# Row moments of h from squares and ones columns instead of turned blocks, in a two-layer hypergraph convolution

### What is the reference?

```python
def hypergraph_conv(x, adj, W, b):
    H = (adj != 0).astype(x.dtype)
    w = adj.reshape(N, -1)[:, :C]                    # first row of adj
    xw = einsum('ncd,hd->nch', x, W)
    Dn = einsum('nce,ne->nc', H, w);  Dn = where(Dn > 0, 1.0 / Dn, 0.0)
    Be = H.sum(axis=1);               Be = where(Be > 0, 1.0 / Be, 0.0)
    m = Be[:, :, None] * einsum('nce,nch->neh', H, xw)
    return Dn[:, :, None] * einsum('nce,neh->nch', H, m) + b

h = relu(hypergraph_conv(x, adj, W1, b1))
h = layer_norm(h, gamma, beta)                       # over 512 features
y = hypergraph_conv(h, adj, W2, b2) + x
out = _layernorm(x + y)                              # over 256 features
```

### What was edited?

The row moments of h come without the turns of h. Two columns of ones behind W2' (258 columns in two of three products of `second`) give the sum of each row with the product itself. For the sum of squares ScalarE squares h^T, GpSimd adds the four blocks into one, TensorE turns this one block for each graph (`turn_squares`), and VectorE sums its rows. The high half of h is copied from SBUF, two blocks to an instruction, and so is the low half. at is one plain float32 product of H^T and the H^T weighed by B^-1 (`square_incidence`); its columns are scaled by D^-1 as it leaves PSUM, with D^-1 spread to all partitions by a store to memory and a load (`spread_d_inv`). adj is read and turned three groups ahead instead of two, and `make_u` is taken in two halves between the parts of `mix`. `second` keeps each graph in a PSUM bank of its own.

```diff
+        d_inv_rows = nc.dram_tensor("d_inv_rows", [2, P, G4], F32, kind="Internal").ap()
...
+            nc.gpsimd.memset(w2_hi[:, :, d_in:WIDE].bitcast(F32), 1.0)
...
+            def spread_d_inv(k, off):
+                g, p = grp(k, off), off % 2
+                wait(sp, d_inv_ready, g + 1)
+                sp.dma_start(d_inv_rows[p], d_inv[:, p]).then_inc(d_rows_out, 16)
+                wait(sp, d_rows_out, 16 * g)
+                sp.dma_start(d_inv_all[:, p], d_inv_rows[p].rearrange("i j -> (i j)").partition_broadcast(P)
+                             ).then_inc(d_all_in[p], 16)
...
+            def add_pair(k, off, i):
+                g = grp(k, off)
+                wait(pool, sq_ready, 2 * g + i + 1)
+                wait(pool, sq_all_ready, g)
+                nc.gpsimd.tensor_tensor(sq_pair[:, i], h_sq[:, 2 * i], h_sq[:, 2 * i + 1], ALU.add
+                                        ).then_inc(pair_ready, 1)
+            def add_squares(k, off):
+                g = grp(k, off)
+                wait(pool, pair_ready, 2 * g + 2)
+                wait(pool, sq_turned, g)
+                nc.gpsimd.tensor_tensor(sq_all[:, :], sq_pair[:, 0], sq_pair[:, 1], ALU.add
+                                        ).then_inc(sq_all_ready, 1)
...
             def iteration(k, off, first, last):
-                if not (last or before_last(k, off)):
-                    edge_columns(k, off + 2)
+                if not first:
+                    h_scale(k, off - 1, (0, 1))
+                residual(k, off, 0)
+                if exists(k, off + 3) and not first:
+                    edge_columns(k, off + 3)
                 if not first:
                     low_v(k, off - 1, 0)
                     low_v(k, off - 1, 1)
+                residual(k, off, 1)
+                add_pair(k, off, 0)
+                add_pair(k, off, 1)
+                add_squares(k, off)
+                if not first:
+                    z_scale(k, off - 1, (0, 1))
                 if not last:
-                    residual(k, off + 1, 0)
                     low_at(k, off + 1)
...
+                if first:
+                    edge_columns(k, off + 3)
...
             def h_block(k, off, hb):
                 g = grp(k, off)
                 wait(act, hid_done, HB * g + hb + 1)
                 if hb == 0:
...
+                    wait(act, h_lo_ready, 2 * g)
                 nc.scalar.activation(h_sb[:, hb], ps_hid[hb % 2][:, :], ACT.Relu, bias=b1_col[:, hb:hb + 1]
                                      ).then_inc(h_ready, 1)
-                nc.scalar.activation(h_hi[:, hb], ps_hid[hb % 2][:, :], ACT.Relu, bias=b1_col[:, hb:hb + 1]
-                                     ).then_inc(h_hi_ready, 1)
+            def h_high(k, off, i):
+                g, two = grp(k, off), slice(2 * i, 2 * i + 2)
+                wait(act, h_ready, HB * g + 2 * i + 2)
+                if i == 0:
+                    wait(act, v_done, G4 * g)
+                nc.scalar.activation(h_hi[:, two], h_sb[:, two], ACT.Copy).then_inc(h_hi_ready, 1)
+            def square(k, off, i):
+                g, two = grp(k, off), slice(2 * i, 2 * i + 2)
+                wait(act, pair_ready, 2 * (g - 1) + i + 1)
+                nc.scalar.activation(h_sq[:, two], h_sb[:, two], ACT.Square).then_inc(sq_ready, 1)
...
             def copy_inc_t(k, off):
                 g = grp(k, off)
...
+                wait(act, s_done, g - 1)
+                nc.scalar.activation(inc_t[:, off % 2], ps_adj[:, 0:256].bitcast(BF16), ACT.Copy
                                      ).then_inc(inc_t_ready, 1)
...
+            def iteration(k, off, first, last):
                 if first:
-                    copy_at_part(k, off + 1)
+                    first_iteration(k, off)
+                    return
+                h_block(k, off, 0)
+                h_block(k, off, 1)
+                v_high(k, off - 1, 0)
+                v_high(k, off - 1, 1)
+                h_high(k, off, 0)
+                h_block(k, off, 2)
+                square(k, off, 0)
+                h_block(k, off, 3)
+                h_high(k, off, 1)
+                if exists(k, off + 3):
+                    copy_inc_t_bf(k, off + 3)
+                square(k, off, 1)
+                if not last:
+                    u_high(k, off + 1)
+                if exists(k, off + 3):
+                    copy_inc_t(k, off + 3)
                 if not last:
                     at_high(k, off + 1)
...
+                normalise(k, off - 1)
...
+            def weigh_edges(k, off):
+                g, p = grp(k, off), off % 2
+                wait(dve, inv_ready, g + 1)
+                wait(dve, inc_t_ready, g + 1)
+                wait(dve, s_done, g - 1)
+                nc.vector.tensor_tensor(edge_inc[:, p], inc_t[:, p],
                                         inv[:, 0:G4].unsqueeze(2).broadcast_to([P, G4, P]), ALU.mult
...
+                                        ).then_inc(edge_inc_ready, 1)
+            def scale_at(k, off):
+                g, p = grp(k, off), off % 2
+                wait(dve, s_done, g + 1)
+                if isinstance(k, int) and g == 0:
+                    dve.wait_ge(d_copied, 1)
+                else:
+                    wait(dve, d_all_in[p], loads(k, off) - (16 if p == 0 else 0))
                 wait(dve, u_done, DB * g)
                 wait(dve, at_hi_ready, g)
                 wait(dve, at_lo_ready, g)
...
+                nc.vector.tensor_tensor(at_sb[:, :, :], ps_adj[:, :].rearrange("p (j i) -> p j i", i=P),
+                                        d_inv_all[:, p].rearrange("p (i j) -> p j i", j=G4), ALU.mult).then_inc(at_ready, 1)
...
+            def h_low(k, off, i):
+                g, two = grp(k, off), slice(2 * i, 2 * i + 2)
+                wait(dve, h_hi_ready, 2 * g + i + 1)
+                wait(dve, v_done, G4 * g)
+                nc.vector.tensor_tensor(h_lo[:, two], h_sb[:, two], h_hi[:, two].bitcast(F32),
                                         ALU.subtract).then_inc(h_lo_ready, 1)
...
+            def sum_squares(k, off):
+                g = grp(k, off)
+                wait(dve, sq_turned, g + 1)
+                nc.vector.tensor_reduce(q_sum[:, :], ps_adj[:, :].rearrange("p (j i) -> p j i", i=P),
+                                        AX.X, ALU.add).then_inc(q_summed, 1)
+            def h_variance(k, off, halves):
+                g, cols, n = grp(k, off), slice(2 * halves[0], 2 * halves[-1] + 2), len(halves)
+                done = 2 * g + halves[-1] + 1
+                wait(dve, v_done, G4 * g + 2 * halves[-1] + 2)
+                nc.vector.tensor_scalar(h_mean[:, cols], ps_v[:, cols, d_in], 1.0 / d_hid, None, ALU.mult
+                                        ).then_inc(h_mean_ready, n)
+                wait(dve, h_mean_ready, done)
+                nc.vector.scalar_tensor_tensor(mean_sq[:, cols], h_mean[:, cols], -1.0, h_mean[:, cols],
+                                               ALU.mult, ALU.mult).then_inc(mean_sq_ready, n)
+                wait(dve, mean_sq_ready, done)
+                wait(dve, q_summed, g + 1)
+                nc.vector.scalar_tensor_tensor(h_raw[:, cols], q_sum[:, cols], 1.0 / d_hid, mean_sq[:, cols],
+                                               ALU.mult, ALU.add).then_inc(h_raw_ready, n)
+                wait(dve, h_raw_ready, done)
+                nc.vector.tensor_scalar(h_var[:, cols], h_raw[:, cols], 0.0, LN_EPS, ALU.max, ALU.add
+                                        ).then_inc(h_var_ready, n)
...
+                    nc.vector.scalar_tensor_tensor(v_sb[:, b], ps_v[:, b, 0:d_in], h_rstd[:, b:b + 1], t_all[:, :],
+                                                   ALU.mult, ALU.add).then_inc(v_ready, 1)
...
             def iteration(k, off, first, last):
...
+                if first:
+                    first_iteration(k, off)
+                    return
+                h_variance(k, off - 1, (0, 1))
+                if exists(k, off + 2):
+                    inverses(k, off + 2)
+                v_rows(k, off - 1, 0)
+                v_rows(k, off - 1, 1)
+                if exists(k, off + 3):
+                    incidence(k, off + 3)
+                if not last:
+                    scale_at(k, off + 1)
                 h_low(k, off, 0)
...
+                z_rows(k, off - 1, 0)
+                z_moments(k, off - 1, 0)
                 h_low(k, off, 1)
...
+                z_rows(k, off - 1, 1)
+                z_moments(k, off - 1, 1)
+                z_variances(k, off - 1, 0)
+                z_variances(k, off - 1, 1)
                 if not last:
                     u_low(k, off + 1, 0)
...
+                    u_low(k, off + 1, 1)
+                if exists(k, off + 2):
+                    weigh_edges(k, off + 2)
+                z_shifts(k, off - 1)
+                sum_squares(k, off)
...
+            def square_incidence(k, off):
+                g, p = grp(k, off), off % 2
```

(197 more changed lines are left out.)

475 lines of the change are left out of this document (169 added, 306 removed).

### What did one profiled run look like?

One profiled execution on the slowest core, in us unless ns is written; L12 is line 12 of the kernel. 1 busy time (PEld: TensorE's weight loads), 2 busy tenths in 40 slices (PEclk: granted clock), 3 DMA queues, 4 the chain that ended last, 5 costly groups with the idle time before them and its releaser, 6 DMA issues.

```text
span 600.7 us, 15267 instructions
## 1 busy us (share of the span) xinstructions
PE 584.4 (97%) x4426; PEld 541.0 (90%) x4426; DVE 535.4 (89%) x1368; ACT 409.7 (68%) x804; POOL 375.6 (63%) x587
## 2 busy tenths in 40 slices
PE   7899999999999999999999999999999999999994
PEld 6689999999999999999999999999999999999993
DVE  3789998999999899998989999899999989999976
ACT  3457686667677667768666767766776866676761
POOL 3427666576666667666657666666766665766653
PEclk9799999999999999999999999999999999999997
DMA  8110323211232221222221122222122322112112
GB/s 238 55 54 2 89 87 89 86 37 52 87 87 87 87 59 41 74 87 87 87 87 34 53 87 87 87 87 62 33 79 87 87 87 87 36 52 70 37 36 70
DMA packets 52102, 43.89 MB, mean 73 GB/s; under 512 B 1652, under 2 KB 51576, under 8 KB 52088
## 3 DMA queue, kind: packets, MB, share of 16 engines
q1 hardware_dynamic: 52088, 43.72, 24.4%
HBM read 26.94 MB, written 16.78 MB: 73 GB/s over the span
## 4 chain that ended last, share of the span: by engine, by line
PE 93%; DVE 2%; issue 1%; ACT 1%; DMA 1%; POOL 0%; SPq 0%; POOLq 0%; DVEq 0%
PE bank L861 30%; PE bank L891 29%; PE bank L841 10%; PE bank L873 10%; PE bank L906 7%; PE bank L829 3%; PE bank L820 2%; PE bank L802 2%; DMA w_rows<-in_L_gnn_W 1%; PE bank L813 1%; PE bank L811 0%; PE bank L913 0%; PE bank L924 0%; PE bank L944 0%; DVE h_stats L616 0%
## 5 line engine op out<-in xcount | busy, mean ns | idle before, releaser
L363 POOL TENSOR_TENSOR v_lo<-v_sb,v_hi 128x512 fp32r<-128x512 f32 x62 | 87.6, 1414 | 127.6 <-ACT v_hi L471 124.9
L891 PE MATMUL bank<-w_hi,h_hi 128*128 128x256 f32 x512 | 145.8, 285 | 0.0
L891 PE MATMUL bank<-w_hi,h_lo 128*128 128x256 f32 x512 | 143.2, 280 | 0.0
L891 PE MATMUL bank<-w_lo,h_hi 128*128 128x256 f32 x512 | 143.1, 280 | 0.0
L430 ACT ACTIVATE h_sb<-bank,b_col 128x512 f32<-128x512 f32 x128 | 88.0, 688 | 68.2 <-PE bank L861 60.0
L609 DVE TENSOR_TENSOR h_lo<-h_sb,h_hi 128x512 fp32r<-128x512 f32 x128 | 123.5, 965 | 6.2 <-ACT h_hi L432 3.5
L486 ACT ACTIVATE out_sb<-z_sb,z_shift,z_rstd 128x256 f32<-128x256 f32 x124 | 67.9, 595 | 79.1 <-POOL z_shift L380 77.4
L861 PE MATMUL bank<-u_hi,w_hi 128*128 128x512 f32 x256 | 104.6, 409 | 0.5 <-ACT h_hi L432 0.5
L861 PE MATMUL bank<-u_hi,w_lo 128*128 128x512 f32 x256 | 102.4, 400 | 0.0
L891 PEld LDWEIGHTS bank<-w_lo,h_hi 128*128 128x128 f32 x512 | 96.3, 188 | 0.0
L891 PEld LDWEIGHTS bank<-w_hi,h_hi 128*128 128x128 f32 x512 | 96.1, 188 | 0.0
(11 more groups left out here) (95 smaller groups left out, 1175.3 us busy)
## 6 DMA issues: line engine op xcount, KB each, us to landing
x_sb<-in_x SPq DMA_DIRECT2D x32, 512.0 KB, 4.7
out<-out_sb SPq DMA_DIRECT2D x31, 512.0 KB, 3.3
adj_sb<-in_adj SPq DMA_DIRECT2D x32, 256.0 KB, 4.6
w_rows<-in_L_gnn_W SPq DMA_DIRECT2D x2, 512.0 KB, 5.9
out<-out_sb SPq DMA_DIRECT2D x2, 256.0 KB, 2.1
gamma_all<-in_L_gnn_gamma SPq DMA_DIRECT2D x1, 256.0 KB, 7.6
beta_all<-in_L_gnn_beta SPq DMA_DIRECT2D x1, 256.0 KB, 7.7
b_all<-in_L_gnn_b SPq DMA_DIRECT2D x1, 128.0 KB, 7.7
```

The source lines that it names most:

```text
L363: nc.gpsimd.tensor_tensor(v_lo[:, rows], v_sb[:, rows], v_hi[:, rows].bitcast(F32), ALU.subtract).then_inc(v_lo_ready, 1)
L891: last = nc.tensor.matmul(acc, h[:, hb, nodes_b], w[:, hb], start=(hb == 0 and i == 0), stop=(hb == HB - 1 and i == 2))
```

### How fast was the old version?

| | |
|---|---|
| time, median of 3 (lowest to highest) | 602.1 us (599.65 to 602.78) |
| span of the profiled execution | 600.7 us |
| TensorE busy | 584.4 us (97%) |
| VectorE busy | 535.4 us (89%) |
| ScalarE busy | 409.7 us (68%) |
| GpSimd busy | 375.6 us (63%) |
| DMA, mean over the span | 73 GB/s |

### What was predicted before the run?

TensorE was taken to bound the kernel before at 17.89 us a group; after the change a serial chain of about 17.9 to 18.3, taken as 18.0, adds 30 x 0.1 = 3 us: 605 us, range 572 to 624.

### Did it help?

New time over old: 1.118, so slower.

The changed kernel took 672.3 us, median of 4 runs (671.69 to 673.57), against 602.12 us: 1.118 times the time of before, with a 95% interval of 1.115 to 1.121. The profiled execution spans 670.2 us against 600.7.

What follows compares the result with a forecast made beforehand.

Steps and rivals of the forecast that it cites:

- TensorE bounds the kernel before: Kernel before: TensorE's lines hold over nine tenths of the chain, 17.89 us without a gap for a group of four graphs.
- A serial chain closes the loop: From the second hidden block through ScalarE, VectorE and GpSimd to the last output block: 17.9 to 18.3 us, taken as 18.0.
- the second low half of h: On VectorE after ScalarE's 6.5 us of copies and passes: 1.3 to 1.9 us for twice the 0.97 row.
- TensorE's wait ahead of the turned squares: At the chain's end, before TensorE's turned squares (0.44 us): TensorE's gain of about 1.9 us a group becomes this wait.
- TensorE's work falls by 1.9 us to 16.0: TensorE, per group: turns of h and scaled incidence go, one turn of four blocks comes; some 545 us in all.
- the float32 product of the incidence with itself: On TensorE, the square of four blocks: about 0.47 us, as much as the 128x256 products it replaces (0.4 us).
- Start and end cancel: Outside the 30 middle groups: the run's start and end were to add no net time to the 3 us more.
- The way to 560 us: ScalarE's passes and GpSimd's sums overlap better, TensorE waits only 0.5 us, groups take 16.5 us; faster had 0.38.

### Why was the prediction wrong?

**The main cause.** On ScalarE the squaring of the last two blocks of h, the second square, stands behind the copy of the turned incidence, which TensorE releases only after the first output block. Behind that square stand in one line GpSimd's two sums of the squares, its two steps for the scale of the last normalisation, VectorE's shift for it, ScalarE's normalisation and the next group's first h block, for which TensorE waits. That closes a loop of 19.65 us a group, where TensorE alone had needed 17.71 before: 58 of the 70 us lost. With that one square moved ahead of the copy, and all work kept, a group took 17.91 us and the kernel 621.0 us instead of 672.3: 51 us came back. One link of the loop is long only by its neighbour: the shift, four numbers to a partition, took 1244 ns beside an instruction of GpSimd, and with that instruction made to wait for the shift it took 164 ns and the kernel 657.1 us.

The last three groups of the changed kernel have no incidence to turn. TensorE's turns of the squares there (start us, us, idle before):

```profile
601.26 0.66 PE L865 MATMUL ps_adj<-ident,sq_all 128*128 128x128 f32 x4 [1.41 <-POOL sq_all L357]
...
618.88 0.60 PE L865 MATMUL ps_adj<-ident,sq_all 128*128 128x128 f32 x4
...
635.88 0.60 PE L865 MATMUL ps_adj<-ident,sq_all 128*128 128x128 f32 x4
```

The wait ends with the last copy, and the last turns lie 17.0 us apart. Part of that fall is less work: with the square moved, where no such wait was left, the same turns also drew together, to 17.0 us from 17.97 (530.72, 548.69, 566.12 and 583.14).

**TensorE bounds the kernel before: right.** It was busy 531.2 of 531.4 us in the middle of that run.

**A serial chain closes the loop, 18.0 us a group: right in kind, wrong in its size and its end. This is the step that failed.** The prediction led the chain from the second hidden block over ScalarE's copies and squares, VectorE's low half of h, the copy of the turned incidence, the second square behind it and GpSimd's two sums to the turned squares and the last output block. The order that makes the loop was in it. It put the sum at 17.9 to 18.3 us, though its terms add up to 17.9 to 18.5, and took 18.0 as 3 us more than before in all; it compared this with one group of 17.89 us, while the mean of the 30 was 17.71, so that 18.0 would have been 9 us more. The loop measured 19.65.

One half of what was missing lies in the chain itself. With the output's scale read from a constant, so that GpSimd's steps for it were off the path and this chain was left, a group took 18.78 us and the kernel 645.9. Of its terms the second low half of h took 2.15 us in the changed kernel (from 316.41), where 1.3 to 1.9 had been put.

The other half, 0.87 us a group, is a branch that the chain left out, the last normalisation: 0.65 and 1.02 us on GpSimd, 1.25 on VectorE, 2.08 and the h block on ScalarE. The prediction does not name these steps; but they stand in the same orders as the chain, behind the sums on GpSimd and ahead of the squares' row sums on VectorE. For this reason the end was wrong too. TensorE's wait ahead of the turned squares, where the prediction let the chain end, is there, 1.4 us a group; but with TensorE turning a block of the squares as soon as ScalarE had made it, without GpSimd's sums, the kernel took 672.8 us, and a wait of the same length stood ahead of the products that wait for the squares' row sums. With both off the path it took 631.1 us, in a single run.

**TensorE's work falls by 1.9 us to 16.0: wrong, it fell by about 0.8.** With the second square moved, TensorE was busy 506.2 / 30 = 16.9 us a group. The term that was mis-sized is the float32 product of the incidence with itself, priced as four of the 16 instructions of a row, 4 x 1.87/16 = 0.47 us: those 16 were eight products of two instructions each, so four blocks are eight instructions, and they took 0.81 us (303.51 to 304.32 in the trace of that run). The products that it replaces took 0.45 us (their row says 3% of the chain, read as 2%). The four output blocks went from 5.66 to 6.05 us (310.37 to 316.98, less the two turns between them). About 0.1 of this is the width: a product within them takes 0.120 us ((315.10 - 312.34) / 23) where it took 0.118 (5.66 / 48). Most of the rest is that the two turns cut them into three pieces, and the first product of a piece takes 0.20 us (310.37 to 310.57).

From the 17.71 us of before, less 1.87 for the turns of h, 0.44 for those of the scaled incidence and 0.45 for the old product, and with 0.81, 0.36 for the turned squares and 0.39 for the output blocks, the sum is 16.5. The hidden blocks, the mix and u, which the new order also cuts into other pieces, took 5.77, 1.52 and 1.94 us in that trace against 5.61, 1.39 and 1.87 before, together the 0.4 us that is left to 16.9. So 0.8 us a group was to be won at most, not 1.9. This did not make the kernel slower; it bounds what any order of this change can win.

**Start and end cancel: wrong.** They cost 11.5 us, 4.2 and 7.3. At the end the row moments now come after the last product: the last group's mix waited 2.4 and 3.7 us in its two halves, 0.8 at most before. What the 4.2 us at the start are was not followed.

**The way to 560 us, ScalarE's passes and GpSimd's sums overlapping better:** it did not come, because the copy stands between the two squares. TensorE's own 16.9 us would not have allowed the 16.5 us a group that it asked for.

### What carries over to other kernels?

When a change takes work from the engine that bounds the kernel, follow every new product through each engine's order until the walk comes back to its start, with the branches that merely share those orders: the longest way round, where it is more than the bounding engine's own work, is the new time of a group. Where the order is free, an instruction that waits for the bounding engine should not stand ahead of one that the bounding engine will wait for: one such swap was worth 51 us of 672 here. A wait in the trace shows where the loop is cut, not what it consists of: take the wait away and see whether it moves.

### What did the runs show of the hardware?

A VectorE instruction of 128x4 elements took 1244 ns beside a GpSimd instruction of 128x512 and 164 ns with that instruction made to wait for it; both read two tensors from SBUF. The low half of h, 128x1024, ranged from 1215 to 2165 ns in the changed kernel. The Trainium skill, SBUF — State Buffer, section "Who interferes with whom", says that a VectorE instruction with two SBUF inputs contends with a GpSimd instruction that reads SBUF, and that the order of issue decides which of two blocks. The trace agrees: in one group of the changed kernel GpSimd's instruction ran from 325.48 to 326.77, and the small VectorE instruction, which started just behind it at 325.54, ended with it at 326.79.

A float32 product of 128x128 by 128 columns showed as two matmul instructions, 0.10 to 0.12 us each: 0.81 us for four products in the run with the second square moved, 1.87 us for eight before.

GpSimd's power of 128x4 took 1.0 us where the one of 128x2 had taken 0.70 in the kernel before, so two halves in one instruction saved 0.4 us.
